# The row-of-C product of four states in sixteen: from VectorE, half by half, to GpSimd, in one piece

## The chip, the cores and the metric

The kernel runs on all 8 cores of one Trainium2 chip, one launch, no exchange between the cores. Its time is that of the slowest core, in device microseconds (us): 950.89 us, the median of 3 runs (950.18 to 954.0). Each core has TensorE (PE, matrix products into PSUM), VectorE (DVE), ScalarE (ACT), GpSimd (POOL, which reaches SBUF alone) and SyncE (SP, which issues the DMAs). Each engine works through its own list of instructions in order, and waits at an instruction until the semaphores named there have reached their values. So what stands behind a waiting instruction on the same engine waits too.

## The reference, cut to what matters

Two gated blocks follow each other. The first adds a Mamba block (times a gate) to x, the second a small attention (times another gate). The change is inside Mamba's recurrence:

```python
def step(h, inp):
    dt_t, B_t, C_t, x_t = inp
    dA = jnp.exp(dt_t[..., None] * A)
    h = dA * h + dt_t[..., None] * B_t[:, None, :] * x_t[..., None]
    y = jnp.sum(h * C_t[:, None, :], axis=-1)
    return (h, y)
```

There are 512 inner channels and 16 states a channel, so h has 16 numbers for each channel. For one state n the recurrence over the tokens is a scan, `h[t] = dA[t] * h[t-1] + drive[t]`, then every `h[t]` is multiplied by `C[t, n]` (the row of C of that state), and the sixteen products are added to y. Behind y come the gate by silu(z), the output projection, a feed-forward layer, and the second block: three pairs of linear layers with normalisation, and the attention.

## The kernel before, in words

Each core owns 256 tokens of each of two sequences. It first works out what all tokens ahead of its own leave in the states (that stage fills the span up to 677 us and is not touched), then treats its own tokens in two chunks of 128 tokens a sequence. Here the change lies. A name with a prime (`scan8a'`) is that of the second chunk, one without is of the first.

A step is one state n of one chunk, 0 to 15. Its data are 128 partitions by 1024 elements (4 groups of channels, 2 sequences, 128 tokens), in two halves a and b of 512 each. Per step:

- `exp` (ACT, L1235): the decays of one half into a PSUM tile called unit. There are three units, used in turn, so half k+3 takes the unit of half k, once that is released.
- `drive` (POOL, L1493, and a small addition at L1500 that puts in the carry of the chunk before): the product of wx with the row of B, both halves in one instruction, into one of two SBUF buffers. It waits until step n-2 has been scanned, since it writes over that step's drive.
- `scan` (DVE, L1687): the recurrence along the tokens, decays from the unit and drive from SBUF, written back over the unit.
- `hc` (DVE, L1695): the unit times the row of C, into one of two SBUF buffers named hc. It waits until the products of step n-2 have been summed.
- `clr` (DVE, L1703): sets the unit's first decay of each sequence back to zero, because the scan wrote over it. The zero is what starts the scan anew at each of a half's four segments.
- `out` (ACT, L1244): saves the unit's last column, the carry for the next chunk. It is what releases the unit to a later `exp`.
- `sum` (PE, L998): adds both halves of hc to y in PSUM.
- `rows` (SP, L1842): the next rows of B and C, by DMA, four buffers in turn.

In between, the same engines do the other work: of chunk 0 the fp4 layers of the gate (`ug`, `scale`, `round` on DVE, `j0in`, `j1in`, `j0out`, `j1out` on POOL), of chunk 1 in addition all that follows chunk 0's y (`op`, `x1`, `b0`, `h1`, the attention's `score`, `attn`, `cadd`), and of chunk 0 the preparation of chunk 1 (`conv`, `lg`, `dt`, `xscale'`, `xround'`, `log1'`, `log2'`, `wx'`). The order of all of them is written out by hand, one table an engine (`PE_TAIL`, `ACT_TAIL`, `DVE_TAIL`, `POOL_TAIL`, `SP_TAIL`). Nothing moves them at run time. After chunk 1's sixteenth step, y goes through everything behind it a second time with no other chunk beside it.

Of the kernel before, what the change touches and what calls it, by code (L numbers as in the profile page):

```python
# [74 lines left out]
NPROD = 2  # L75

# [60 lines left out]
    scan8b hc8a clr8a hc8b conv1' round1 scan9a clr8b scan9b hc9a clr9a hc9b clr9b scan10a scan10b hc10a clr10a
    scan11a scan11b hc10b hc11a clr10b hc11b clr11a lg' clr11b scan12a scan12b hc12a clr12a scan13a hc12b clr12b
    scan13b hc13a dt' hc13b clr13a scan14a hc14a clr13b clr14a scan14b hc14b scan15a xround' scan15b hc15a hc15b
    clr14b clr15a clr15b yg scan0a' hc0a' scan0b' clr0a' hc0b' clr0b' scan1a' scan1b' scan2a' hc1a' hc1b' clr1a'  # L140
    hc2a' clr1b' clr2a' scan2b' scan3a' op hc2b' clr2b' hc3a' scan3b' hc3b' ug0' clr3a' scan4a' scan4b' clr3b'
# [1 line left out]
    scan7a' hc6a' hc6b' clr6a' clr6b' scan7b' scan8a' x1 xadd hc7a' hc7b' clr7a' hc8a' x1s round1' scan8b' clr7b'
    clr8a' hc8b' clr8b' b0s scan9a' scan9b' hc9a' hc9b' clr9a' clr9b' scan10a' hc10a' scan10b' clr10a' scan11a'
    score scan11b' hc10b' hc11a' clr10b' clr11a' hc11b' h1 attn cadd scan12a' clr11b' scan12b' hc12a' hc12b'
    scan13a' clr12a' b1s hc13a' clr12b' scan13b' hc13b' scan14a' hc14a' clr13a' clr13b' clr14a' scan14b' hc14b'
# [2143 lines left out]
```

## Time and profile before

| | |
|---|---|
| time, median of 3 runs | 950.89 us |
| the profiled execution's own time | 959.75 us |
| its span, on the slowest core (core 6) | 958.0 us |
| spans of the eight cores in it | 937.0 to 958.0 us |
| first scan to last scan of the own tokens, on core 6 | 681.39 to 866.78 us |
| busy in the whole span: DVE, POOL, ACT, PE | 706.9, 610.6, 606.0, 691.1 us |

The page's timings are of one execution, on the slowest core. A row of the timeline has the start and the length in us, the engine, the line, the operation, the tile written and the tiles read, the shapes, how many instructions are merged in it, and in brackets how long the engine sat idle just before and what ended that. The end of a row is its start plus its length. Neighbouring instructions of DVE overlap by a tenth of a microsecond or so where the second does not need the first.

### The profile page before, as it was taken

What the parts mean: (1) busy time and instruction counts of PE and PEld (TensorE: products, weight loads), DVE (VectorE), ACT (ScalarE), POOL (GpSimd) and SP (SyncE); (2) the same over time, 40 slices, a digit from 0 to 9 for tenths busy, and PEclk for the clock granted to TensorE, in tenths of its full rate; (3) what the DMA queues carried; (4) which work ended last, traced back from release to release, by engine and by line L of the source; (5) the groups of instructions that cost most, each with busy time, mean ns of one, the idle gap of its engine ahead of it and who ended that gap; (6) DMA issues with size and microseconds to landing.
All of it is one profiled execution on the core that took longest, in us unless ns stands there. A gap on an engine that the chain in (4) does not pass through costs nothing. (4 is left out here: it accounts for less than half of the span.)

```text
span 958.0 us, 9002 instructions; the slowest of 8 cores (937.0 to 958.0 us)
## 1 busy us (share of the span) xinstructions
PE 691.1 (72%) x2016; PEld 376.3 (39%) x2016; DVE 706.9 (74%) x1713; ACT 606.0 (63%) x1156; POOL 610.6 (64%) x396
## 2 busy tenths in 40 slices
PE   1888756997997988979779771440446787686885
PEld 1544322443443433424334220220334566465653
DVE  1889675868948859978779699577799988794132
ACT  1026058788768779897877797577556776373322
POOL 2583089798577667987778775939765855660110
PEclk9997967885886877969979886665679699798988
DMA  7601321516212012111111111110111111110000
GB/s 184 191 1 40 100 80 39 126 49 183 48 39 69 29 40 68 39 49 39 48 39 40 50 41 44 32 30 20 66 55 43 58 29 61 33 45 1 1 0 22
DMA packets 43142, 51.98 MB, mean 54 GB/s; under 512 B 10374, under 2 KB 37442, under 8 KB 42962
## 3 DMA queue, kind: packets, MB, share of 16 engines
q1 hardware_dynamic: 41602, 51.03, 18.9%
q10 hardware_dynamic: 1488, 0.40, 0.3%
q14 instruction: 36, 0.29, 0.1%
q8 instruction: 16, 0.26, 0.1%
HBM read 50.59 MB, written 0.82 MB: 54 GB/s over the span
## 5 line engine op out<-in xcount | busy, mean ns | idle before, releaser
L718 POOL TENSOR_TENSOR pwb<-pdrive,pbrow 128x896 f32<-128x896 f32 x192 | 395.1, 2093 | 142.9 <-DVE pwb L919 79.1
L796 ACT ACTIVATE y_ps<-plater,aneg 128x448 f32<-128x448 f32 x342 | 207.8, 624 | 104.9 <-DVE pwb L919 101.2
L919 DVE SCALAR_TENSOR_TENSOR pwb<-y_ps,pwb 128x448 f32<-128x448 f32 x342 | 204.0, 620 | 70.9 <-ACT y_ps L796 51.9
L820 PE MATMUL bank<-pu,pconv 128*128 128x448 f32 x384 | 163.1, 584 | 3.6 <-POOL pu L701 3.6
L919 DVE SCALAR_TENSOR_TENSOR pwb<-unit,pwb 128x448 f32<-128x448 f32 x170 | 105.6, 621 | 24.7 <-ACT unit L796 16.0
L796 ACT ACTIVATE unit<-plater,aneg 128x448 f32<-128x448 f32 x170 | 105.9, 623 | 24.2 <-DVE pwb L919 18.7
L820 PEld LDWEIGHTS bank<-pu,pconv 128*128 128x128 f32 x384 | 77.9, 205 | 86.9 <-issue 81.6
L1493 POOL TENSOR_TENSOR drive<-wx,rows 128x1024 f32<-128x1024 f32 x32 | 76.0, 2376 | 36.5 <-DVE unit L1687 29.1
L654 PE MATMUL unit<-pxp,ident 16*128 16x448 f32 x64 | 43.1, 762 | 65.5 <-DVE pwb L910 65.5
L1687 DVE TENSOR_TENSOR_SCAN unit<-unit,drive 128x512 f32<-128x512 f32 x64 | 76.3, 1220 | 12.7 <-ACT unit L1235 10.0
L910 DVE TENSOR_TENSOR pwb<-pdrive,unit 128x896 f32<-128x896 f32 x64 | 69.2, 1081 | 9.6 <-issue 9.6
L1235 ACT ACTIVATE unit<-dt,aneg 128x254 f32<-128x254 f32 x128 | 54.5, 465 | 0.8
L998 PE MATMUL y_ps<-ident,hc 128*128 128x128 f32 x256 | 40.1, 313 | 20.6 <-DVE hc L1695 20.6
L820 PE MATMUL unit<-pu,pconv 128*128 128x448 f32 x128 | 52.1, 562 | 0.0
L840 PE MATMUL bank<-psoft,ident 128*128 128x448 f32 x96 | 51.6, 623 | 0.0
L654 PEld LDWEIGHTS unit<-pxp,ident 16*128 16x128 f32 x64 | 11.9, 231 | 89.2 <-issue 87.2
L998 PEld LDWEIGHTS y_ps<-ident,hc 128*128 128x128 f32 x256 | 34.2, 162 | 28.2 <-DVE hc L1695 24.6
L1695 DVE TENSOR_TENSOR hc<-unit,rows 128x512 f32<-128x512 f32 x64 | 42.8, 683 | 0.8
L840 PE MATMUL bank<-pdrive,ident 128*128 128x448 f32 x48 | 29.1, 694 | 19.2 <-ACT psoft L781 18.5
L831 PE MATMUL bank<-pxp,w_dt 16*128 16x448 f32 x48 | 33.5, 836 | 10.8 <-DVE pxp L881 10.4
L1244 ACT ACTIVATE carry<-unit 128x4 f32<-128x4 f32 x64 | 10.1, 169 | 45.4 <-DVE unit L1703 45.3
L820 PEld LDWEIGHTS unit<-pu,pconv 128*128 128x128 f32 x128 | 25.3, 197 | 25.5 <-issue 25.5
(306 smaller groups left out, 1269.6 us busy)
## 6 DMA issues: line engine op xcount, KB each, us to landing
pbrow<-before_rows SPq DMA_DIRECT2D x96, 224.0 KB, 3.1
rows<-rows_scratch SPq DMA_DIRECT2D x32, 256.0 KB, 3.3
px<-in_before_dram SPq DMA_DIRECT2D x13, 448.0 KB
w_f<-in_L_attn_ffn_w_dram SPq DMA_DIRECT2D x2, 1024.0 KB
w_l<-in_L_ffn_qweights_dram SPq DMA_DIRECT2D x1, 1536.0 KB, 8.7
lora_scale<-in_L_ffn_scales_dram SPq DMA_DIRECT2D x2, 768.0 KB, 7.8
w_in<-in_L_attn_in_proj_w_dram SPq DMA_DIRECT2D x2, 512.0 KB, 9.6
psoft<-in_L_attn_conv_w_dram SPq DMA_DIRECT2D x1, 1024.0 KB, 18.6
```

The lines of the kernel that those rows point to most:

```text
L654: nc.tensor.matmul(pwide[:, 0:BLK], ident[0:NS, n:n + 1].to_broadcast([NS, P]), pxp[k % 2][0:NS, :], start=True, stop=True).then_inc(b_pe, 1)
L718: nc.gpsimd.tensor_tensor(dst, w, row, ALU.mult).then_inc(b_wb_pool, 1)
L796: nc.scalar.activation(pdecay[q % NDEC][:, 0:BLK], plater[k % 2][:, g, 0:BLK], ACT.Exp, scale=aneg[:, g, n:n + 1]).then_inc(b_decay, 1)
L820: last = t.matmul(pbank[name, k][:, 0:BLK], pconv[:, j, tap, g * P:(g + 1) * P], pu[:, j, NTAP - 1 - tap:NTAP - 1 - tap + BLK], start=(j = ...
L840: last = t.matmul(pbank[f"dt{g}", k][:, 0:BLK], one[:, :], part, start=(n == 0), stop=(n == 3))
L910: v.tensor_tensor(*wb_operands(s), ALU.mult).then_inc(b_wb_dve, 1)
L919: v.scalar_tensor_tensor(pwb[s % NWB][:, j, :], pdecay[(2 * s + j) % NDEC][:, 0:BLK], 1.0, pwb[s % NWB][:, j, :], ALU.mult, ALU.mult, accu ...
L998: last = t.matmul(y_ps[j][:, g * P:(g + 1) * P], hc[n % NPROD][:, g * B + j, :], ident[:, :], start=False, stop=(n == NS - 1), is_transpos ...
L1235: last = a_.activation(u[:, k * TOK:(k + 1) * TOK].rearrange("p (b t) -> p b t", b=B)[:, :, 1:TC], dt[p][:, g, :].rearrange("p (b t) -> p ...
L1493: g_.tensor_tensor(drive[n % 2][:, :, :].rearrange("p (g b) t -> p g b t", b=B), wx[p][:, :, :].rearrange("p g (b t) -> p g b t", b=B), ro ...
L1687: v.tensor_tensor_scan(u[:, :], u[:, :], d, 0.0, ALU.mult, ALU.add).then_inc(S["scan_done"], 1)
L1695: v.tensor_tensor(hc[n % NPROD][:, 4 * half:4 * half + 4, :].rearrange("p (g b) t -> p g b t", b=B), unit_of(ch, n, half)[:, :].rearrange( ...
```

## The change

States 2, 6, 10 and 14 of either chunk (8 of 32 steps) are treated in another way. Their scan reads the unit as before, but writes into the hc buffer in SBUF. The unit's zeros stay, so there is no `clr`. `out` takes the carry from hc, and waits for the scan alone. One POOL instruction, `hcp`, of 128x1024, multiplies hc in place by the row of C; it waits until both halves have been scanned and both carries saved. `sum` and the DMA of the rows four steps later wait for `hcp` instead of `hc`. On ACT the `out` of half b of these states moves ahead by one to four places. The tables have `hcp2`, `hcp6`, `hcp10` and `hcp14` right behind `drive3`, `drive7`, `drive11` and `drive15`, in both chunks; the `hc` and `clr` of these states are gone from DVE's.

```diff
+POOL_HC = (2, 6, 10, 14)
...
-    drive1 drive2 fa' drive3 fix1 drive4 fb' j0in drive5 drive6 j0out drive7 drive8 j1in drive9 drive10 j1out
+    drive1 drive2 fa' drive3 hcp2 fix1 drive4 fb' j0in drive5 drive6 j0out drive7 hcp6 drive8 j1in drive9 drive10 j1out
...
+        def product_done(ch, n):
+
+            if n < 0:
+                ch, n = ch - 1, n + NS
+            if n in POOL_HC:
+                return at("drive_ready", ch, 2 * (n + 2) + POOL_HC.index(n) + 1)
+            return at("hc_done", ch, 2 * on_vector(n))
...
-                pe.wait_ge(*at("hc_done", ch, 2 * n + 2))
+                pe.wait_ge(*product_done(ch, n))
...
-                act.wait_ge(*at("unit_clear", ch, 2 * n + half + 1))
+                if n in POOL_HC:
+                    act.wait_ge(*at("scan_done", ch, 2 * n + half + 1))
+                    last = hc[n % NPROD][:, 4 * half:4 * half + 4, TC - 1]
+                else:
+                    act.wait_ge(*at("unit_clear", ch, 2 * on_vector(n) - 1 + half))
+                    last = unit_of(ch, n, half)[:, :].rearrange("p (s t) -> p s t", t=TC)[:, :, TC - 1]
...
+            elif name[:3] == "hcp":
+
+                n = int(name[3:])
+                pool.wait_ge(*at("scan_done", ch, 2 * n + 2))
+                pool.wait_ge(*at("carry_saved", ch, 2 * n + 2))
+                now = hc[n % NPROD][:, :, :].rearrange("p (g b) t -> p g b t", b=B)
+                g_.tensor_tensor(now, now, rows[n % NROWB][:, 1, :].rearrange("p (b t) -> p b t", b=B)[:, None, :, :]
+                                 .to_broadcast([P, DG, B, TC]), ALU.mult).then_inc(S["drive_ready"], 1)
...
-                v.tensor_tensor_scan(u[:, :], u[:, :], d, 0.0, ALU.mult, ALU.add).then_inc(S["scan_done"], 1)
+                h_out = u[:, :]
+                if n in POOL_HC:
+                    h_out = hc[n % NPROD][:, 4 * half:4 * half + 4, :].rearrange("p s t -> p (s t)")
+                    if half == 0:
+                        dve.wait_ge(*hc_free(ch, n))
+                v.tensor_tensor_scan(h_out, u[:, :], d, 0.0, ALU.mult, ALU.add).then_inc(S["scan_done"], 1)
...
-                sp.wait_ge(*at("hc_done", ch, 2 * (n + 1 - NROWB)))
+                sp.wait_ge(*product_done(ch, n - NROWB))
```

DVE's list at steps 6 to 8 of chunk 0, before (`scan6a` to `scan8a`; a scan is listed as SCALAR_TENSOR_TENSOR):

```order
L1687 SCALAR_TENSOR_TENSOR unit0<-unit0,drive 128x512
L1687 SCALAR_TENSOR_TENSOR unit1<-unit1,drive 128x512
L1695 TENSOR_TENSOR hc<-unit0,rows 128x512
L1703 MEMSET unit0 128x4
L1695 TENSOR_TENSOR hc<-unit1,rows 128x512
L1703 MEMSET unit1 128x4
L1687 SCALAR_TENSOR_TENSOR unit2<-unit2,drive 128x512
L1687 SCALAR_TENSOR_TENSOR unit0<-unit0,drive 128x512
L1687 SCALAR_TENSOR_TENSOR unit1<-unit1,drive 128x512
```

The same place of DVE's list now:

```order
L1724 SCALAR_TENSOR_TENSOR hc<-unit0,drive 128x512
L1724 SCALAR_TENSOR_TENSOR hc<-unit1,drive 128x512
L1724 SCALAR_TENSOR_TENSOR unit2<-unit2,drive 128x512
L1724 SCALAR_TENSOR_TENSOR unit0<-unit0,drive 128x512
L1724 SCALAR_TENSOR_TENSOR unit1<-unit1,drive 128x512
```

Two products and two clears are gone, and five scans (6a, 6b, 7a, 7b, 8a) now stand in a row.

POOL's list from `drive11` to `log2'` of chunk 0, before (L1573 is `xin'`, the two of wide are `log1'` and `log2'`):

```order
L1493 TENSOR_TENSOR drive<-wx,rows 128x1024
L1500 TENSOR_TENSOR drive<-drive,fix 128x8
L1573 TENSOR_TENSOR q<-xn,x_rcp 128x512
L1493 TENSOR_TENSOR drive<-wx,rows 128x1024
L1500 TENSOR_TENSOR drive<-drive,fix 128x8
L1493 TENSOR_TENSOR drive<-wx,rows 128x1024
L1500 TENSOR_TENSOR drive<-drive,fix 128x8
L1555 TENSOR_TENSOR wide<-wx,wide 128x1024
L1560 TENSOR_TENSOR wide<-wide,dt 128x1024
```

The same place of POOL's list now:

```order
L1517 TENSOR_TENSOR drive<-wx,rows 128x1024
L1524 TENSOR_TENSOR drive<-drive,fix 128x8
L1532 TENSOR_TENSOR hc<-hc,rows 128x1024
L1605 TENSOR_TENSOR q<-xn,x_rcp 128x512
L1517 TENSOR_TENSOR drive<-wx,rows 128x1024
L1524 TENSOR_TENSOR drive<-drive,fix 128x8
L1517 TENSOR_TENSOR drive<-wx,rows 128x1024
L1524 TENSOR_TENSOR drive<-drive,fix 128x8
L1587 TENSOR_TENSOR wide<-wx,wide 128x1024
L1592 TENSOR_TENSOR wide<-wide,dt 128x1024
```

The product of state 10 (L1532) stands ahead of `xin'` and `drive12`.

POOL's list from `drive3'` to `drive5'` of chunk 1, before (L1513 is `fix1'`, the four of op_sm are `op`, the statistics of the norm behind chunk 0's output projection):

```order
L1493 TENSOR_TENSOR drive<-wx,rows 128x1024
L1500 TENSOR_TENSOR drive<-drive,fix 128x8
L1513 TENSOR_TENSOR fix<-first,carry 128x64
L1493 TENSOR_TENSOR drive<-wx,rows 128x1024
L1500 TENSOR_TENSOR drive<-drive,fix 128x8
L1473 TENSOR_TENSOR op_sm<-op_mv,epsc 128x2
L1475 TENSOR_TENSOR op_sm<-op_sm,mhalf 128x2
L1477 TENSOR_TENSOR op_sm<-op_mv,op_sm 128x2
L1479 TENSOR_TENSOR op_sm<-op_sm,mone 128x2
L1493 TENSOR_TENSOR drive<-wx,rows 128x1024
```

The same place of POOL's list now:

```order
L1517 TENSOR_TENSOR drive<-wx,rows 128x1024
L1524 TENSOR_TENSOR drive<-drive,fix 128x8
L1532 TENSOR_TENSOR hc<-hc,rows 128x1024
L1545 TENSOR_TENSOR fix<-first,carry 128x64
L1517 TENSOR_TENSOR drive<-wx,rows 128x1024
L1524 TENSOR_TENSOR drive<-drive,fix 128x8
L1497 TENSOR_TENSOR op_sm<-op_mv,epsc 128x2
L1499 TENSOR_TENSOR op_sm<-op_sm,mhalf 128x2
L1501 TENSOR_TENSOR op_sm<-op_mv,op_sm 128x2
L1503 TENSOR_TENSOR op_sm<-op_sm,mone 128x2
L1517 TENSOR_TENSOR drive<-wx,rows 128x1024
```

The product of state 2 stands ahead of `fix1'`, `drive4'` and `op`.

## Rows read from the trace of the kernel before

**Rows 1.** Busy us of PE, PEld, DVE, ACT, POOL in the scans' stretch.

```profile
677.00:867.00 190.00, 130.61 (x626) 99.74 (x626) 167.50 (x291) 120.28 (x288) 119.95 (x113) 0.85 0.15 48
```

**Rows 2.** The scan's line L1687: whom DVE waited for, then who waited for it.

```profile
  POOL drive L1500: 2.5, 1
...
  POOL drive L1493: 29.1, 14
```

**Rows 3.** Groups by form: count, then busy us, mean ns, idle before.

```profile
L1506 POOL TENSOR_TENSOR wx<-dt,xc 128x1024 f32<-128x1024 f32 x2 | 4.7, 2356 | 1.5 <-DVE dt L1735 1.5
...
L897 DVE TENSOR_TENSOR_SCAN plater<-pones,plater,bank 128x448 f32<-128x448 f32 x18 | 20.5, 1138 | 0.0
```

**Rows 4.** Timeline of POOL, then of DVE, at `drive4` and `scan4a`.

```profile
697.02 0.21 POOL L1500 TENSOR_TENSOR drive<-drive,fix 128x8 f32<-128x8 f32 x1
...
700.88 2.34 DVE L1687 TENSOR_TENSOR_SCAN unit<-unit,drive 128x512 f32<-128x512 f32 x2
```

**Rows 5.** Timeline of DVE, then of POOL, at steps 6 to 8 of chunk 0.

```profile
717.69 2.34 DVE L1687 TENSOR_TENSOR_SCAN unit<-unit,drive 128x512 f32<-128x512 f32 x2
719.94 1.40 DVE L1695 TENSOR_TENSOR hc<-unit,rows 128x512 f32<-128x512 f32 x2
...
721.45 3.46 DVE L1687 TENSOR_TENSOR_SCAN unit<-unit,drive 128x512 f32<-128x512 f32 x3
...
720.17 2.36 POOL L1493 TENSOR_TENSOR drive<-wx,rows 128x1024 f32<-128x1024 f32 x1 [4.25 <-DVE unit L1687]
722.61 0.21 POOL L1500 TENSOR_TENSOR drive<-drive,fix 128x8 f32<-128x8 f32 x1
```

**Rows 6.** Timeline of ACT, POOL and DVE from step 10 of chunk 0 on.

```profile
743.61 0.87 ACT L1235 ACTIVATE unit<-dt,aneg 128x254 f32<-128x254 f32 x2
...
741.56 1.06 POOL L1573 TENSOR_TENSOR q<-xn,x_rcp 128x512 f32<-128x512 f32 x1
742.74 2.35 POOL L1493 TENSOR_TENSOR drive<-wx,rows 128x1024 f32<-128x1024 f32 x1
...
749.89 2.35 DVE L1687 TENSOR_TENSOR_SCAN unit<-unit,drive 128x512 f32<-128x512 f32 x2 [0.76 <-ACT unit L1235]
...
758.25 1.22 DVE L1687 TENSOR_TENSOR_SCAN unit<-unit,drive 128x512 f32<-128x512 f32 x1
...
762.12 1.22 DVE L1687 TENSOR_TENSOR_SCAN unit<-unit,drive 128x512 f32<-128x512 f32 x1
```

**Rows 7.** Timeline of DVE and POOL at `xround'` and `drive0'`.

```profile
764.16 2.72 DVE L1670 TENSOR_TENSOR q<-q 128x512 f32<-128x512 f32 x1
766.91 0.69 DVE L1672 TENSOR_TENSOR q<-q 128x512 f32<-128x512 f32 x1
...
763.79 2.54 POOL L1493 TENSOR_TENSOR drive<-wx,rows 128x1024 f32<-128x1024 f32 x1
```

**Rows 8.** Timeline of DVE, POOL and ACT, `scan2b'` to `scan4a'`.

```profile
783.86 2.35 DVE L1687 TENSOR_TENSOR_SCAN unit<-unit,drive 128x512 f32<-128x512 f32 x2 [1.71 <-ACT unit L1235]
...
788.00 0.20 POOL L1473 TENSOR_TENSOR op_sm<-op_mv,epsc 128x2 f32<-128x2 f32 x1
...
784.95 0.87 ACT L1235 ACTIVATE unit<-dt,aneg 128x254 f32<-128x254 f32 x2
...
789.65 1.09 ACT L1213 ACTIVATE hx<-s,op_sm 128x256 f32<-128x256 f32 x2 [0.87 <-POOL op_sm L1479]
...
793.38 2.35 DVE L1687 TENSOR_TENSOR_SCAN unit<-unit,drive 128x512 f32<-128x512 f32 x2 [1.34 <-ACT unit L1235]
```

**Rows 9.** Timeline of DVE and POOL at steps 6 to 8 of chunk 1.

```profile
812.38 3.46 DVE L1687 TENSOR_TENSOR_SCAN unit<-unit,drive 128x512 f32<-128x512 f32 x3 [2.51 <-ACT unit L1235]
...
818.23 2.35 DVE L1687 TENSOR_TENSOR_SCAN unit<-unit,drive 128x512 f32<-128x512 f32 x2 [1.07 <-ACT unit L1235]
...
811.29 1.39 POOL L1573 TENSOR_TENSOR q<-hq,j_rcp 128x704 f32<-128x704 f32 x1
```

**Rows 10.** Timeline of DVE at `scan14b'`.

```profile
861.69 1.23 DVE L1687 TENSOR_TENSOR_SCAN unit<-unit,drive 128x512 f32<-128x512 f32 x1 [1.07 <-ACT unit L1235]
```

More of the change, by code:

```diff
@@ L133 @@
     | | | f | | | | | | conv0 | | | conv1 | | | | | | | | | | | | xscale lg | | | dt | | | | | xround scan0a hc0a
-    scan0b hc0b clr0a scan1a clr0b hc1a scan1b clr1a hc1b f' clr1b scan2a hc2a clr2a scan2b hc2b scan3a scan3b clr2b
+    scan0b hc0b clr0a scan1a clr0b hc1a scan1b clr1a hc1b f' clr1b scan2a scan2b scan3a scan3b
     hc3a clr3a hc3b ug0 clr3b scale0 scan4a scan4b ug1 hc4a clr4a hc4b clr4b round0 scan5a hc5a scan5b hc5b clr5a
-    scale1 clr5b xscale' scan6a scan6b hc6a clr6a hc6b clr6b scan7a scan7b scan8a hc7a clr7a conv0' hc7b clr7b
@@ L137 @@
[L137 to L141, printed above, removed]
@@ L142 @@
-    scale0' hc4a' clr4a' ug1' round0' hc4b' scale1' clr4b' scan5a' scan5b' hc5a' hc5b' clr5a' clr5b' scan6a' scan6b'
[L143 to L146, printed above, removed]
@@ L147 @@
-    scan15a' clr14b' hc15a' clr15a' scan15b' hc15b' yg' clr15b' op' h2 b2s x1' xadd' x1s' b0s' score' h1' attn'
+    scale1 clr5b xscale' scan6a scan6b scan7a scan7b scan8a hc7a clr7a conv0' hc7b clr7b
+    scan8b hc8a clr8a hc8b conv1' round1 scan9a clr8b scan9b hc9a clr9a hc9b clr9b scan10a scan10b
+    scan11a scan11b hc11a hc11b clr11a lg' clr11b scan12a scan12b hc12a clr12a scan13a hc12b clr12b
+    scan13b hc13a dt' hc13b clr13a scan14a clr13b scan14b scan15a xround' scan15b hc15a hc15b
+     clr15a clr15b yg scan0a' hc0a' scan0b' clr0a' hc0b' clr0b' scan1a' scan1b' scan2a' hc1a' hc1b' clr1a'
+     clr1b' scan2b' scan3a' op hc3a' scan3b' hc3b' ug0' clr3a' scan4a' scan4b' clr3b'
@@ new lines @@
+    scale0' hc4a' clr4a' ug1' round0' hc4b' scale1' clr4b' scan5a' scan5b' hc5a' hc5b' clr5a' clr5b' scan6a' scan6b'
+    scan7a' scan7b' scan8a' x1 xadd hc7a' hc7b' clr7a' hc8a' x1s round1' scan8b' clr7b'
+    clr8a' hc8b' clr8b' b0s scan9a' scan9b' hc9a' hc9b' clr9a' clr9b' scan10a' scan10b' scan11a'
+    score scan11b' hc11a' clr11a' hc11b' h1 attn cadd scan12a' clr11b' scan12b' hc12a' hc12b'
+    scan13a' clr12a' b1s hc13a' clr12b' scan13b' hc13b' scan14a' clr13a' clr13b' scan14b'
+    scan15a' hc15a' clr15a' scan15b' hc15b' yg' clr15b' op' h2 b2s x1' xadd' x1s' b0s' score' h1' attn'
@@ L151 @@
     | | | | fa | fb | | | | | | | | | | | | | | | | | | | | | | log1 log2 | wx | | | | xin arg fix0 drive0 xout
-    drive1 drive2 fa' drive3 fix1 drive4 fb' j0in drive5 drive6 j0out drive7 drive8 j1in drive9 drive10 j1out
-    drive11 xin' drive12 drive13 log1' log2' drive14 arg' drive15 wx' fix0' drive0' xout' drive1' drive2' drive3'
-    fix1' drive4' op drive5' s0b j0in' drive6' j0out' drive7' j1in' drive8' x1 drive9' drive10' j1out' diff hb0 b0
-    drive11' drive12' drive13' drive14' b1 drive15' hb1 op' hb2 s0b' b2 x1' hb0' diff' b0' b1' hb1' hb2' b2'
+    drive1 drive2 fa' drive3 hcp2 fix1 drive4 fb' j0in drive5 drive6 j0out drive7 hcp6 drive8 j1in drive9 drive10 j1out
+    drive11 hcp10 xin' drive12 drive13 log1' log2' drive14 arg' drive15 hcp14 wx' fix0' drive0' xout' drive1' drive2' drive3' hcp2'
+    fix1' drive4' op drive5' s0b j0in' drive6' j0out' drive7' hcp6' j1in' drive8' x1 drive9' drive10' j1out' diff hb0 b0
+    drive11' hcp10' drive12' drive13' drive14' b1 drive15' hcp14' hb1 op' hb2 s0b' b2 x1' hb0' diff' b0' b1' hb1' hb2' b2'
 """
@@ L418, in unit_of, with drive_made, on_vector, hc_free @@
             return unit[((ch * NS + n) * 2 + half) % NUNIT]
+        def drive_made(ch, n):
+            return at("drive_ready", ch, 2 * n + 2 + sum(m + 1 < n for m in POOL_HC))
+        def on_vector(n):
+            return sum(m not in POOL_HC for m in range(n + 1))
+        def product_done(ch, n):
[4 more added lines that the diff above has]
+            return at("hc_done", ch, 2 * on_vector(n))
+        def hc_free(ch, n):
+            return at("y_summed", ch, n + 2 - NPROD) if n >= NPROD else at("y_summed", ch - 1, NS + n + 2 - NPROD)
         def rows_in(ch, n):
@@ L1701, in dve_step @@
                 n, half = int(name[3:-1]), "ab".index(name[-1])
[L1702 removed]
+                dve.wait_ge(*at("hc_done", ch, 2 * on_vector(n) - 1 + half))
                 v.memset(unit_of(ch, n, half)[:, :].rearrange("p (s t) -> p s t", t=TC)[:, :, 0], 0.0)\
```

28 lines of the change are left out of this document (12 added, 16 removed).

## The prediction, made before the result was known

> **What bounds the kernel now.** I read the busy time of the stretch that the change touches first, then the waits of the scan's line, then the timelines of DVE, POOL and ACT side by side, step for step. In the 190 us of the own tokens' scans DVE is busy for 167.50 us and POOL for 119.95 [rows 1]. So DVE sets the pace, and POOL has 70 us to spare. But these are sums. The second view tells when POOL's work falls due: fourteen times, for 29.1 us in all, POOL stood idle at a drive until DVE had finished a scan, while DVE waited for a drive once, 2.5 us at the very first scan [rows 2]. Most drives therefore start the moment `scan` n-2 ends, and they are ready before `scan` n needs them. What counts for this change is how much earlier, because `hcp` of state n also starts when `scan` n has ended, and stands on POOL ahead of `drive` n+2. The reader should take from the rows the distance between the end of a drive and the start of its scan; the rest of the working compares that with what now comes in between.
>
> **What is removed.** A pair of products and its clears takes DVE 1.5 us: `hc6a` starts at 719.94, the next scan at 721.45 [rows 5]. Eight pairs are 12 us, at most.
>
> **What is added.** Eight POOL instructions of 128x1024. The trace has none that works in place on hc, but two with as many elements of SBUF on both sides, 2.36 us each [rows 3], and the drive with its row broadcast the same way takes as long [rows 5]. I take 2.4 with the start. The scan now writes SBUF instead of PSUM. An earlier scan does that, 1.14 us for 448 elements [rows 3], which is 1.30 for 512 against 1.22 [rows 10]; at most 0.1 more on 16 scans, 1.3 us, and by the same distance it could be less. I take nothing. The `out` of these states waits for less than before, and it must run before `hcp`.
>
> **Step by step.** Times are those of the old trace, and each term is the lateness that the place adds to what DVE then has.
>
> Step 2, chunk 0: `drive4` is ready at 697.23 and its scan starts at 700.88 [rows 4]. `hcp2` takes 2.4 of these 3.6 us. Its cover holds, but `scan3a` now waits for `drive3`, so nothing is won either. I take 0; without the cover it would be what is missing from 2.4.
>
> Step 6, chunk 0: `drive8` is ready at 722.82 (722.61 + 0.21). `scan8a` is the last of the three scans that end at 724.91 (721.45 + 3.46), so it starts 1.2 earlier, at 723.71: 0.9 us is spare [rows 5]. Now `hcp6` begins at about 720.3, behind `scan6b` (end 720.03) and its `out`, and ends at 722.7. `drive8` ends at 725.4 (2.36, 0.21 and gaps [rows 5]). `scan8a` starts at 725.4 instead of 723.71: +1.7. The 1.5 us that DVE won are spent in front of it, and `hc7a`, the convolution and `scan8b` are queued behind it. PE's `sum6` waits as long, with chunk 1's `xi1'` behind it, which the convolution needs only later.
>
> Steps 10 to 15, chunk 0: `exp11b` ends at 744.48 and `out10b` stands behind it on ACT [rows 6], so `hcp10` runs from 744.7 to 747.1. Behind it on POOL are `xin'` (1.06) and `drive12`, which ran at 741.56 and 742.74 [rows 6]; `drive12` now ends at 750.8 against `scan12a` at 749.89. From there POOL has no slack: `drive13`, `log1'`, `log2'`, `drive14` are 9.9 us more (four of 2.36 and two small additions), so `scan14a` starts at 760.7, not 758.25. Part is given back, since no products of state 14 follow on DVE. At `scan15a` (762.12 before) I am left with 1.7. That is the low end of this term.
> Then come collisions. `L1670` lasted 2.72 us while its like lasted 0.69, and its end lies just behind that of `drive0'`, 766.33 [rows 7]: with both inputs in SBUF it stood still for 2.0 us while POOL's instruction ran. Now `hcp14`, `wx'` and `drive0'` are all queued when the four instructions of `xround'` come, where one met one before, and `drive14` starts as `dt'` is released. That is three more meetings, 2.0 each: 7.7 at the high end. I take two, 5.7, as it is the one row of its kind and shows POOL slipping in between two instructions of DVE.
>
> Steps 2' to 4', chunk 1: `op` waited for nothing but its statistics and began at 788.00; ACT's `opn` followed at 789.65, and `exp4a'` stands behind it, which `scan4a'` at 793.38 waited for [rows 8]. Now `exp3b'` ends at 785.82, `out2b'` at 786.0, `hcp2'` at 788.5, `fix1'` at 788.8, `drive4'` at 791.4, and only then `op` begins: +3.4, with a few hundredths from the longer list on ACT +3.5. DVE has nothing to put in between, and PE's feed-forward layer hangs on the same norm. Of the two products that it no longer has one lay beside the wait of 1.71. On SP the rows of state 6 now wait for `hcp2'`, and those of state 5 are issued behind them; it ends about when the old product of half b did, so I cost that at nothing.
>
> Steps 6' to 8': the scans of 6a', 6b', 7a' start at 812.38 and end at 815.84. `scan6b'` ends at 814.73, so `hcp6'` ends at 817.4. `j1in'` (1.39), which ran at 811.29, is behind it, then `drive8'`, to 821.4. `scan8a'` started at 819.36, the second of the pair at 818.23 [rows 9]: +2.1. The 1.07 that `scan7b'` waited for ACT is won and lost again.
>
> Step 10': one product of 0.7 leaves DVE's path; two small instructions of `score` come to lie beside `hcp10'` and `drive12'`. From -0.7 to +3.3 with two collisions; I take one, +1.3.
>
> Step 14': `exp14b'` waited behind `hc14a'`, and DVE 1.07 for it [rows 10]. This and the products go, about 2 us, but `sum14'` then waits for `hcp14'`, which ends some 3 us after `scan14b'`. From -2.0 to 0; I take -1.0.
>
> Sum: 1.7 + 5.7 + 3.5 + 2.1 + 1.3 - 1.0 = +13.3 us; from the low ends 6.3, from the high ends 18.3. What follows chunk 1's last scan runs alone and moves along in full. On the profiled execution's 959.75 us this is 1.39%; on the median of 950.89, **964 us**.
>
> **The rivals.**
> Queue without collisions: one place alone speaks for them [rows 7], and moved instructions may miss each other. Then 1.7 + 1.7 + 3.5 + 2.1 - 0.7 - 1.0 = 7.3, 958 us.
> Every meeting blocks: all four of `xround'` and `dt'`, and both of `score`: 1.7 + 7.7 + 3.5 + 2.1 + 3.3 - 1.0 = 17.3, 968 us. The one row has POOL winning the gap between two DVE instructions; whether it always does the trace can't tell. The Trainium skill (SBUF — State Buffer, Who interferes with whom) says that an instruction of VectorE with two inputs in SBUF and one of GpSimd that reads SBUF share a port pair, and whoever starts first holds it to its end. By that rule this would be the case, and the row agrees with it (2.72 us against 0.69).
> Hidden product, the other side: POOL's 70 spare us take the eight products, and DVE keeps its win. The mechanism is that `hcp` fits between the end of a drive and the next scan; it decides wherever the spare time exceeds 2.4 us. For it speaks DVE's busy share and step 2. If it held at all eight, less the two wins that lie beside waits [rows 8, 9], 12 - 3 = 9 us, 942 us. Against it stand 0.9 us at `scan8a` and the queue at `op`.
> Half and half: `drive8`, `op` and `drive8'` are late as computed, but DVE's freed 12 us are used elsewhere more than I see, and the collisions that are there now (2.0 at `xround'`) go. Then +1 to +3, about 953 us.
>
> **How the numbers follow.** Forecast with some collisions 0.46; queue alone 0.27; every meeting 0.10; half and half 0.11; hidden 0.06. For 8 times in 10 the range reaches from 953 to 970: it takes in the forecast's own ends (957 to 969), the queue, and half of the half-and-half case; below it I leave 0.12, above 0.08. The forecast's side alone, all cases of lateness, is 957 to 970. What a measurement can tell from no change is about 0.5%, 4.75 us: faster (below 946.1) 0.06, within 0.12, slower (above 955.6) 0.82.
>
> **What would show it.** In the new profile DVE should stand idle about 3 us for POOL ahead of `scan8a`, some 4 us more than before ahead of `scan4a'`, with ACT's `opn` waiting for `op`, and about 4 us ahead of `scan8a'`. The group of `hcp` should be 8 at 2.36 us. `scan12a`, `scan14a`, `scan15a` should wait for POOL, and two of the four instructions of `xround'` should last over 2 us. From the first scan to the last the stretch should be 13 us longer, and what follows as long as before. I am wrong if DVE's waits for POOL stay under 3 us in all, if `op` starts as early as before, or if the stretch is shorter.

## The result, and the profile after

The changed kernel takes **960.94 us** (median of 4 runs, 959.22 to 963.27) against 951.52 us for the kernel before (4 runs): a ratio of 1.0114, 95% interval 1.0079 to 1.0148 (the quotient of the two medians, 1.0099, lies inside it). It is slower by about 1%. Predicted were 964 us, 13 more than before; measured are 9.4 more. In a few executions, whatever the kernel, one die ran at a lower granted clock and the time was some per cent longer; the times, medians and ratios here are of the others.

The two profiled executions alone would not have shown it: 959.75 us before, 959.22 after, spans of 958.0 and 957.4 us. The reason lies ahead of the stretch that was changed. On core 6, the slowest of the execution before, the first scan starts at 681.4 us; on core 7, the slowest after, at 665.6. So I count everything from the first scan. From there to the end of the last scan it is 185.4 us before and 201.4 after (+16.0), and on all eight cores 185.2 to 185.9 against 201.1 to 201.7. What follows the last scan takes 91.1 to 91.3 us before, 88.7 to 89.1 after (90.4 on core 7).

First the busy times of the stretch, cut as [rows 1] is, from 4.39 us ahead of the first scan to 0.22 behind the last. The columns are the length, then PE, PEld, DVE, ACT, POOL, the granted clock, the DMA share and GB/s.

```profile
661.25:867.21 205.96, 134.37 (x619) 105.05 (x620) 167.18 (x259) 120.49 (x288) 138.40 (x121) 0.81 0.14 45
```

DVE has 32 instructions less (259 for 291) and is as busy as before (167.18 for 167.50): what the products no longer take, other instructions take longer, since the profile counts an instruction that stands still as busy. POOL is busy 18.5 us more. Next the scan's line, now L1724, against [rows 2], and the group of the products:

```profile
L1724 DVE TENSOR_TENSOR_SCAN unit<-unit,drive x48: 1200/1222/1232, 665.6 to 865.8; 128x512 f32<-128x512 f32 x48
L1724 DVE TENSOR_TENSOR_SCAN hc<-unit,drive x16: 1196/1223/1224, 674.1 to 862.6; 128x512 f32<-128x512 f32 x16
its engine sat idle before it (us, times) until:
  ACT unit L1255: 12.0, 6
  POOL drive L1524: 10.7, 5
...
  POOL drive L1517: 19.5, 10
...
L1532 POOL TENSOR_TENSOR hc<-hc,rows x8: 2341/2346/2358, 679.1 to 864.7; 128x1024 f32<-128x1024 f32 x8
```

A scan into SBUF takes 1223 ns, one into PSUM 1222: writing to the other memory costs nothing. DVE now waits for POOL's drives five times, for 10.7 us; before it was once, 2.5 us. The product takes 2.35 us.

Now the places. Step 6 of chunk 0, POOL and then DVE, against [rows 5]:

```profile
704.92 2.34 POOL L1532 TENSOR_TENSOR hc<-hc,rows 128x1024 f32<-128x1024 f32 x1 [4.51 <-ACT carry L1269]
707.22 2.35 POOL L1517 TENSOR_TENSOR drive<-wx,rows 128x1024 f32<-128x1024 f32 x1
...
709.89 1.23 DVE L1724 TENSOR_TENSOR_SCAN unit<-unit,drive 128x512 f32<-128x512 f32 x1 [3.09 <-POOL drive L1524]
```

`hcp6` runs first, `drive8` behind it, and DVE stands for 3.09 us ahead of `scan8a`. The next fence has steps 2' to 4' of chunk 1, POOL, ACT and DVE, against [rows 8]:

```profile
780.42 2.36 POOL L1532 TENSOR_TENSOR hc<-hc,rows 128x1024 f32<-128x1024 f32 x1 [4.66 <-ACT carry L1269]
...
783.01 2.36 POOL L1517 TENSOR_TENSOR drive<-wx,rows 128x1024 f32<-128x1024 f32 x1
...
785.60 0.19 POOL L1497 TENSOR_TENSOR op_sm<-op_mv,epsc 128x2 f32<-128x2 f32 x1
...
787.24 1.10 ACT L1233 ACTIVATE hx<-s,op_sm 128x256 f32<-128x256 f32 x2 [5.19 <-POOL op_sm L1503]
...
790.97 1.23 DVE L1724 TENSOR_TENSOR_SCAN unit<-unit,drive 128x512 f32<-128x512 f32 x1 [5.47 <-ACT unit L1255]
```

`hcp2'`, `drive4'`, and only then `op`; ACT stands 5.19 us for it, and DVE 5.47 us for ACT's `exp4a'`. It was 1.34 before. Steps 6' to 8', POOL and DVE, against [rows 9]:

```profile
812.70 2.35 POOL L1532 TENSOR_TENSOR hc<-hc,rows 128x1024 f32<-128x1024 f32 x1 [3.77 <-ACT carry L1269]
815.01 1.38 POOL L1605 TENSOR_TENSOR q<-hq,j_rcp 128x704 f32<-128x704 f32 x1
816.36 2.34 POOL L1517 TENSOR_TENSOR drive<-wx,rows 128x1024 f32<-128x1024 f32 x1
...
819.02 1.23 DVE L1724 TENSOR_TENSOR_SCAN unit<-unit,drive 128x512 f32<-128x512 f32 x1 [4.43 <-POOL drive L1524]
```

Last, steps 10 to 15 of chunk 0: first the five instructions of DVE that are held, and one that is not (`lg'`, `dt'`, the four of `xround'`), then what POOL does at `xround'`; against [rows 6, 7]:

```profile
734.74 2.52 DVE L1766 TENSOR_SCALAR wide<-wx 128x1024 f32<-128x1024 f32 x1 [1.33 <-ACT wx L1344]
...
744.75 3.27 DVE L1771 TENSOR_TENSOR dt<-wide 128x1024 f32<-128x1024 f32 x1 [0.69 <-POOL wide L1592]
...
752.48 2.42 DVE L1697 TENSOR_SCALAR q<-q 128x512 int32<-128x512 int32 x1
754.93 2.46 DVE L1700 TENSOR_SCALAR q<-q 128x512 f32<-128x512 f32 x1
757.42 0.69 DVE L1702 TENSOR_TENSOR q<-q 128x512 f32<-128x512 f32 x1
758.14 2.71 DVE L1704 TENSOR_TENSOR q<-q 128x512 f32<-128x512 f32 x1
...
752.26 2.35 POOL L1532 TENSOR_TENSOR hc<-hc,rows 128x1024 f32<-128x1024 f32 x1 [0.96 <-ACT carry L1269]
754.57 2.53 POOL L1538 TENSOR_TENSOR wx<-dt,xc 128x1024 f32<-128x1024 f32 x1
757.06 0.50 POOL L1545 TENSOR_TENSOR fix<-first,carry 128x64 f32<-128x64 f32 x1
757.52 2.78 POOL L1517 TENSOR_TENSOR drive<-wx,rows 128x1024 f32<-128x1024 f32 x1
```

Before, `xround'` met POOL once, at `drive0'`. Now its first instruction ends 0.3 us behind `hcp14`, the second 0.3 behind `wx'`, the fourth 0.55 behind `drive0'`; only the third slips through.

### The profile page after: what moved, and what is told of

Same layout as the page of the kernel before. It is cut to its first block and busy times, and to the rows that moved or that the text cites. A ratio compares the mean times of both kernels' runs of the same rounds, so it can differ in the third digit from the quotient of the medians.

```text
span 957.4 us, 8978 instructions; the slowest of 8 cores (952.2 to 957.4 us)
## 1 busy us (share of the span) xinstructions
PE 668.3 (70%) x2016; PEld 372.9 (39%) x2016; DVE 706.4 (74%) x1681; ACT 608.0 (64%) x1156; POOL 629.6 (66%) x404
## 5 line engine op out<-in xcount | busy, mean ns | idle before, releaser
L840 PE MATMUL bank<-pu,pconv 128*128 128x448 f32 x384 | 152.3, 552 | 3.6 <-POOL pu L721 3.6
L840 PEld LDWEIGHTS bank<-pu,pconv 128*128 128x128 f32 x384 | 73.6, 194 | 80.5 <-issue 75.3
L674 PE MATMUL unit<-pxp,ident 16*128 16x448 f32 x64 | 41.1, 728 | 67.4 <-DVE pwb L930 67.4
L1724 DVE TENSOR_TENSOR_SCAN unit<-unit,drive 128x512 f32<-128x512 f32 x48 | 57.5, 1220 | 17.6 <-POOL drive L1524 10.7
L1018 PE MATMUL y_ps<-ident,hc 128*128 128x128 f32 x256 | 43.1, 331 | 30.8 <-DVE hc L1731 20.8
L1018 PEld LDWEIGHTS y_ps<-ident,hc 128*128 128x128 f32 x256 | 37.6, 173 | 37.8 <-DVE hc L1731 23.5
L840 PE MATMUL unit<-pu,pconv 128*128 128x448 f32 x128 | 49.4, 538 | 0.0
L860 PE MATMUL bank<-psoft,ident 128*128 128x448 f32 x96 | 49.1, 596 | 0.0
L851 PE MATMUL bank<-pxp,w_dt 16*128 16x448 f32 x48 | 33.6, 839 | 12.3 <-DVE pxp L901 11.8
L1269 ACT ACTIVATE carry<-unit 128x4 f32<-128x4 f32 x48 | 7.9, 171 | 46.4 <-DVE unit L1739 46.3
L1532 POOL TENSOR_TENSOR hc<-hc,rows 128x1024 f32<-128x1024 f32 x8 | 18.8, 2347 | 22.1 <-ACT carry L1269 22.1
## 6 DMA issues: line engine op xcount, KB each, us to landing
psoft<-in_L_attn_conv_w_dram SPq DMA_DIRECT2D x1, 1024.0 KB, 18.5
```

The source lines that it names most:

```text
L674: nc.tensor.matmul(pwide[:, 0:BLK], ident[0:NS, n:n + 1].to_broadcast([NS, P]), pxp[k % 2][0:NS, :], start=True, stop=True).then_inc(b_pe, 1)
L840: last = t.matmul(pbank[name, k][:, 0:BLK], pconv[:, j, tap, g * P:(g + 1) * P], pu[:, j, NTAP - 1 - tap:NTAP - 1 - tap + BLK], start=(j = ...
L851: last = t.matmul(pbank[name, k][:, 0:BLK], w_dt[32:48, g * P:(g + 1) * P], pxp[k % 2][32:48, :], start=True, stop=True)
L860: last = t.matmul(pbank[f"dt{g}", k][:, 0:BLK], one[:, :], part, start=(n == 0), stop=(n == 3))
L1018: last = t.matmul(y_ps[j][:, g * P:(g + 1) * P], hc[n % NPROD][:, g * B + j, :], ident[:, :], start=False, stop=(n == NS - 1), is_transpos ...
L1724: v.tensor_tensor_scan(h_out, u[:, :], d, 0.0, ALU.mult, ALU.add).then_inc(S["scan_done"], 1)
```

## The experiments

"Late" is the start of a scan counted from the first scan, less the same in the kernel before; the table has the slowest core of each profiled execution, and the last row is the end of the last scan. In the changed kernel the cores agree within 0.7 us; where they part in an experiment, the text says so. The experiments start from the changed kernel; they count GpSimd's semaphore by each instruction's place in the table of the order, and differ otherwise in the lines shown.

| late, us | changed | e1 | e2 | e3 | e4 | e5 | e6 | e7 | e8 | e9 | e10 |
|---|---|---|---|---|---|---|---|---|---|---|---|
| scan8a | 1.9 | -0.7 | 1.9 | -0.6 | 1.9 | -0.2 | 1.9 | 0.4 | -0.9 | -0.9 | -0.9 |
| scan12a | 3.2 | -0.7 | 3.2 | 0.9 | 2.5 | 0.1 | 3.2 | 1.0 | -0.4 | -0.4 | -0.4 |
| scan0a' | 9.6 | 2.4 | 9.6 | 7.3 | 6.6 | 0.0 | 6.0 | 1.5 | -0.4 | -0.4 | -0.4 |
| scan4a' | 13.3 | 3.9 | 9.6 | 10.6 | 9.9 | 0.0 | 9.3 | 1.5 | -0.2 | -0.2 | -0.2 |
| scan8a' | 15.4 | 3.7 | 11.5 | 8.7 | 11.8 | -1.8 | 11.3 | -0.4 | -1.7 | -2.0 | -2.0 |
| scan12a' | 17.4 | 5.6 | 13.8 | 10.8 | 14.1 | -0.1 | 12.9 | 0.1 | 2.1 | -0.3 | 2.0 |
| last, end | 16.0 | 4.1 | 12.3 | 9.4 | 12.6 | -1.5 | 12.3 | -1.4 | 0.6 | -1.5 | 2.0 |

**e1: a thin product.**

```
-g_.tensor_tensor(now, now, row, ALU.mult)
+g_.tensor_tensor(now[:, :, :, 0:1], now[:, :, :, 0:1], row[:, :, :, 0:1], ALU.mult)
```

> GpSimd's product of states 2, 6, 10 and 14 stays where it stands, with its waits, but multiplies one of the 128 columns of each sequence (8 elements of a partition for 1024); the rest of the product is left out. 'Late' is the start of a scan counted from the first scan, less the same in the kernel before; the changed kernel has scan8a late by 1.9 us, scan0a' by 9.6, scan4a' by 13.4, scan8a' by 15.4, and the last scan by 16.0. Theory A (the time is that of the product in GpSimd's queue, 2.35 us each, ahead of the next drive): an instruction of about 0.25 us takes its place, so 2.1 us go at each product that counts: scan8a late by -0.2, scan0a' by 3 to 5 (from 9.6), scan4a' 2.1 more than scan0a' would give with 3.8 less 2.1 = 1.7 in that term, last scan late by 3 to 6. Theory B (the time is in VectorE's instructions that stand still beside GpSimd's): drives and wx' meet VectorE as before, only meetings with the product go (two or three of 2.0): last scan late by 10 to 12. Theory C (the scan that writes SBUF, or the out that reads it, costs): no change, late by 16.

Measured: the thin product takes 0.22 us and stands in the same places behind the same waits. The last scan is late by 4.1 on the slowest core and by 2.5 to 2.7 on the other seven. So 12 to 13 of the 16 us hang on the product's length: theory A, not C, and not B alone. A thin product shortens the queue and its own meetings with VectorE together; e2, e4 and e6 part the two. Of what is left 3.1 us come between `scan13a` and `scan0a'`. There, DVE and then POOL:

```profile
747.72 3.28 DVE L1786 TENSOR_TENSOR dt<-wide 128x1024 f32<-128x1024 f32 x1
...
755.45 2.58 DVE L1712 TENSOR_SCALAR q<-q 128x512 int32<-128x512 int32 x1
758.06 0.43 DVE L1715 TENSOR_SCALAR q<-q 128x512 f32<-128x512 f32 x1
...
755.40 2.34 POOL L1553 TENSOR_TENSOR wx<-dt,xc 128x1024 f32<-128x1024 f32 x1
```

With nothing of the product in the way `wx'` meets the first instruction of `xround'`: later places on POOL make meetings of their own, with work that was there before.

**e2: op first.**

```
-drive3' hcp2' fix1' drive4' op drive5'        -rows6' rows5'
+drive3' fix1' drive4' op hcp2' drive5'        +rows5' rows6'
```

> In chunk 1 alone the product of state 2 stands behind the small operations of the output norm (op) on GpSimd, no longer ahead of drive4'; and SP issues the rows of state 5 ahead of those of state 6, which wait for this product. Theory A: op begins when its statistics are there, 3.5 us earlier; scan4a' is late by 9.9 instead of 13.4, and the last scan by 12.2 instead of 16.0, if nothing gives it back. Theory B (meetings): VectorE meets nothing at op, so scan4a' stays late by 13.4. A third way: GpSimd's product now lies ahead of drive5', and scan5a' comes later by up to 2.4, so that half of it goes again.

Measured: `scan4a'` late by 9.6, as late as `scan0a'`; the last by 12.3. The whole term of 3.7 us goes and nothing gives it back: theory A. The third way did not come.

**e3: state 6 behind its drive.**

```
-hcp6 drive8      -hcp6' j1in' drive8'      -sum5 sum6 xi1' z0'
+drive8 hcp6      +j1in' drive8' hcp6'      +sum5 xi1' z0' sum6
```

> The product of state 6 stands behind drive8 on GpSimd in both chunks (in chunk 1 behind j1in' and drive8'), and on TensorE the sum of state 6 behind xi1' and z0', which the convolution waits for. Theory A: drive8 and drive8' start when the scans of state 6 end. scan8a is late by 0 or less instead of 1.9, scan8a' follows scan7b' at once: about 4 us earlier than in the changed kernel by the two steps together (late by 11 to 12 instead of 15.4), last scan late by about 12. Theory B: a product moved still meets the same number of VectorE's instructions: last scan late by 15 to 17. Price that A could miss: the products end 2.4 us later, and hc8a waits for the sum of state 6; that has 8 us of room.

Measured: `scan8a` as A has it (-0.6), but `scan8a'` late by 8.7, not 11 to 12: 6.7 us gained, not 4. 4.0 of them come at the steps 6' to 8' (from `scan4a'` on), where only 2.1 were lost. The change has a gain there too, which was hidden: `scan7b'` starts 2.5 us earlier against its neighbour `scan7a'` in every kernel that has state 6 of chunk 1 on POOL. The two products of state 6 that stood between them (1.4 us with their clears) are gone, and so is the wait of 1.07 us for `exp7b'`, which stands behind `out6a'` on ACT. With the drive first, it stays.

**e4: state 10 behind its drive.**

```
-drive11 hcp10 xin' drive12 drive13
+drive11 xin' drive12 hcp10 drive13
```

> In chunk 0 alone the product of state 10 stands behind xin' and drive12 on GpSimd, ahead of drive13. Theory A (queue): drive12 ends about 5 us earlier, and scan12a is late by 0.5 to 1 instead of 3.2; the steps 12 to 15 come earlier by 2.4 or less, since drive13 is behind the product now. Theory B (meetings): VectorE's lg' at its place runs beside whatever GpSimd does then, drive13 in place of drive12, and takes 2.5 us as before; scan12a stays late by 3, scan0a' by 9.6.

Measured: `scan12a` late by 2.5 (B was nearer), `scan0a'` by 6.6 (A: 3.0 us earlier, a little more than its 2.4). Both are needed: at `lg'` it is a meeting that holds DVE, whichever of POOL's instructions stands there,

```profile
737.22 2.06 DVE L1778 TENSOR_SCALAR wide<-wx 128x1024 f32<-128x1024 f32 x1 [1.32 <-ACT wx L1356]
...
736.38 2.35 POOL L1529 TENSOR_TENSOR drive<-wx,rows 128x1024 f32<-128x1024 f32 x1
```

(DVE, then POOL's `drive13`; 0.69 us in the kernel before). Behind it the shorter queue counts: counted from the first scan POOL begins `drive14` 3.0 us earlier than in the changed kernel, so `dt'` no longer waits for `log2'` (0.69) and takes 1.71 us in place of 3.27.

**e5: no product at all.**

```
-pe.wait_ge(*product_done(ch, n))          (the sum of a state on GpSimd)
+pe.wait_ge(*at("carry_saved", ch, 2 * n + 2))
-hcp2, hcp6, hcp10, hcp14 in the order of both chunks
```

> The change with GpSimd's eight products taken out (this part of the computation is left out): the sum of such a state waits for its two outs alone, nothing comes into GpSimd's queue, VectorE has eight pairs of products and clears less. It shows what VectorE's freed 12 us are worth when nobody pays for them. Theory A1: VectorE sets the pace, as its busy share says (167.5 of 190 us): the last scan is late by -9 (12 less two pairs that lay beside waits). Theory A2: at most of the eight places the chain over ScalarE, TensorE and GpSimd's other work keeps the pace, and the freed time turns into waiting: with the thin product the last scan was late by +2.6, of which 8 times 0.25 of queue and three meetings are GpSimd's; so here late by 0 to -3, scan0a' by about -1 to 0, scan4a' no earlier than scan0a'.

Measured: `scan0a'` late by 0.0, the last scan by -1.5 (-1.5 to -5.3 over the cores). In time it is 947.05 us in its one run. The stretch, cut as [rows 1] is:

```profile
667.38:855.84 188.46, 135.53 (x626) 102.45 (x626) 158.23 (x259) 119.84 (x288) 119.63 (x113) 0.82 0.16 49
```

DVE is busy 9.3 us less than before, and the stretch is 1.5 us shorter. Theory A2: what VectorE is spared turns into waiting. From the first scan to the end of the last DVE's waits grow from 16.6 to 24.7 us: those for the drives by 4.3, those for TensorE by 3.7, those for ScalarE by 0.1.

But the cores part here, most of all behind `scan8a'`. The last scan is late by -5.1 to -5.3 on cores 0, 3 and 5, and by -1.5 to -2.9 on the other five. Core 0, then core 6, in the 4 us from the start of `v1` on (four matmuls of the attention, ahead of those on TensorE that `h1` waits for):

```profile
822.90:826.90 4.00, 4.00 (x20) 3.17 (x21) 3.45 (x8) 3.96 (x8) 2.71 (x3) 1.00 0.01 4
...
832.71:836.71 4.00, 4.00 (x13) 2.94 (x14) 3.33 (x7) 3.96 (x8) 2.71 (x3) 0.60 0.02 4
```

On the three cores the granted clock was 1.00 there, on the five 0.60 to 0.62; the same parts the slowest core of e1 (0.62) from its other seven (1.00). So the 1.5 us hold a loss that goes with TensorE's clock: with the eight products left out and the orders as they are, the scans win between 1.5 and 5.3 us, where the busy time promised 9.

**e6: state 14 of chunk 0 given back.** On ACT `out14b` stands behind `gatem` again, as in the kernel before.

```
-drive15 hcp14 wx' fix0' drive0'      -scan14a clr13b scan14b scan15a xround'
+drive15 wx' fix0' drive0'            +scan14a hc14a clr13b clr14a scan14b hc14b scan15a xround'
```

> One of the eight products is given back: state 14 of chunk 0 is multiplied and cleared by VectorE again, as in the kernel before; the other seven stay on GpSimd. It tells what the meetings at xround' cost. Theory A with meetings (as in the prediction): xround' meets wx' and drive0' only, not the product as well; two of its four instructions are free again (-2.0 each), the products of state 14 cost VectorE up to 1.5: scan15b late by 5 to 6.5 (from 8.95), the last scan by 12 to 13.5. Rival: GpSimd's queue is full there anyway, and wx' and drive0' come up to meet the instructions that the product met: scan15b late by 8 to 10, the last scan by 15 to 17.

Measured: `scan15b` late by 6.0, the last by 12.3: as A has it. `xround'` on DVE:

```profile
761.45 0.41 DVE L1709 TENSOR_SCALAR q<-q 128x512 int32<-128x512 int32 x1
761.89 0.43 DVE L1712 TENSOR_SCALAR q<-q 128x512 f32<-128x512 f32 x1
762.35 2.73 DVE L1714 TENSOR_TENSOR q<-q 128x512 f32<-128x512 f32 x1
765.11 0.69 DVE L1716 TENSOR_TENSOR q<-q 128x512 f32<-128x512 f32 x1
```

One meeting, with `drive0'`, as in [rows 7]. One product of 2.35 us, itself behind `drive15`, had cost two more meetings of 2.0 us. DVE gets two products and two clears more, and is 3.6 us earlier at `scan0a'`.

**e7: seven products behind their drives.** The moves of e2, e3, e4 and e6 in one, and `hcp2` behind `drive4`, `hcp10'` behind `drive12'`.

> A version made of the parts: state 2, 6 and 10 of both chunks are multiplied on GpSimd behind drive4, drive8, drive12 (in chunk 1 behind op, behind drive8', behind drive12'), state 14 in chunk 1 alone. If the terms add up: 16.0 less 3.7 (op first), less 6.6 (state 6), less 3.4 (state 10 of chunk 0), less about 3 (state 14 of chunk 0): last scan late by -0.7, between -3 and +2. If the products merely push the next drive late instead (drive13, drive5'), the parts do not add up: late by +3 or more.

Measured: late by -1.4 at the end, inside what the sum of the parts gives; 944.53 us in its one run.

**e8: three products.** State 6 of both chunks behind the drives, state 14 of chunk 1; the rest on VectorE.

> A version with the change only where the runs show room: state 6 of both chunks, behind drive8 and drive8', and state 14 of chunk 1 on GpSimd; the other five products on VectorE as in the kernel before. Expected from the runs: scan9a late by -0.3 (state 6 of chunk 0), -2 more at the steps 6' to 8' less 0.8 given back at scan9a', -1.5 at 14': last scan late by -3 (-4 to -1.5). On the time that is 0.2 to 0.4 %, 946 to 949 where the kernel before takes 950; what comes before the first scan varies by more than that from core to core, so the comparison may show no difference. Rival: the chain ahead of scan9a' (norm x1, the matmuls of b0) does not depend on the scans and takes the -2 back: last scan late by -1 to -2.

Measured: 944.63 us (10 runs) against 948.97 for the kernel before (12 runs), a ratio of 0.996, 95% interval 0.994 to 0.9981: faster by 0.4%. But the step to it missed, and so did the rival: up to `scan8a'` as expected (-1.7), then late by 2.1 at `scan12a'`, on six of the eight cores by about as much, and at the last scan by 0.6 where -3 was expected. On core 1 it is -2.4 and -3.9, on core 2 0.5 and -1.0. One row of PE tells core 7 from core 1, the four matmuls of `v1`; behind it the windows from there on:

```profile
829.54 2.08 PE L1204 MATMUL bank<-w_qkv,ops 128*128 128x256 f32 x4 [2.64 <-DVE prod L1856]
...
822.60 1.13 PE L1204 MATMUL bank<-w_qkv,ops 128*128 128x256 f32 x4 [1.75 <-DVE prod L1856]
...
829.54:833.60 4.06, 4.06 (x11) 2.91 (x12) 3.96 (x9) 3.97 (x8) 2.77 (x3) 0.50 0.01 4
...
822.60:826.20 3.60, 3.60 (x17) 2.86 (x18) 3.56 (x9) 3.56 (x8) 2.31 (x3) 1.00 0.02 5
```

On core 7 TensorE stood still for 2.64 us ahead of them and then had a granted clock of 0.50 (1.2 GHz), on core 1 for 1.75 us and had 1.00 (2.4 GHz). Core 1 loses nothing between `scan8a'` and `scan12a'`, core 7 loses 3.8 us: at half the clock the chain took back more than was won. How long TensorE had stood still does not decide it by itself. In the kernel before it was 1.92 to 2.09 us, with a mean clock of 1.00 over the 4 us from `v1` on, on every core, in the changed one 1.88 to 1.90 with 0.57 to 0.62 on every core, and core 2 of e10 had 2.46 us and 1.00. What does, no run here shows.

**e9: five products.** As e8, and states 2 (behind `op`) and 10 (behind `drive12'`) of chunk 1.

> A version that joins what paid: in chunk 0 state 6 alone is multiplied on GpSimd, behind drive8; in chunk 1 states 2 (behind op), 6 (behind drive8'), 10 (behind drive12') and 14. If the parts add up as measured: -0.3 to scan0a' (as with three states), then -2.9 in chunk 1 (as in the version with all behind): last scan late by -3.2, -4 to -2, on every core; with what follows 2 us shorter, the time is 942 to 944.5, 0.5 to 0.7 % below the kernel before. Rival: state 10 of chunk 1 costs at score what the three-state version lost there to TensorE's chain; then no faster than that one (944.6).

Measured: 944.45 us (11 runs) against 947.86 (17 runs), ratio 0.9949, 95% interval 0.9929 to 0.997: faster than the kernel before by 0.3 to 0.7%. In the scans it wins 1.5, not 3.2: the parts do not add up, and against e8 it is no faster that could be told, as the rival said. Most of what is missing goes between `scan8a'` and `scan12a'`, where e9 loses 1.7 us and e7, from which the parts were taken, 0.5. From `v1` on the granted clock was 0.57 to 0.60 on all cores of e9, and 1.00 on all cores of e7. That the clock alone makes the difference is not shown.

**e10: state 6 alone.**

> Only state 6 (of both chunks, behind drive8 and drive8') is multiplied on GpSimd; state 14 of chunk 1 is back on VectorE, as in the kernel before. It asks what made the part behind the last scan 2 us shorter in every changed kernel so far (87 to 90 us against 91.1 to 91.3). Theory T1: state 14 did: its sum comes late and stands directly ahead of sum15' and the matmuls with w_ao, so TensorE comes to these from work and not from 2.8 us of idleness; then the part behind the last scan is 91 +- 0.5 again, and the last scan comes 1.5 us later than with three states. Theory T2: it is a matter of which granted clock the execution happens to have there: 87 to 90 again.

Measured: behind the last scan 88.4 to 89.0 us, without state 14 too. T1 falls. The last scan comes 1.4 us later than in e8, so that is about what state 14 of chunk 1 is worth. For T2 speak the windows from the end of the last scan on, for the kernel before, e10 and e8:

```profile
866.78:957.96 91.18, 67.22 (x254) 49.33 (x254) 23.88 (x62) 25.35 (x46) 11.76 (x15) 0.84 0.02 6
...
856.12:945.08 88.96, 64.91 (x254) 47.78 (x254) 23.88 (x62) 25.25 (x46) 11.73 (x15) 0.87 0.02 6
...
853.94:941.06 87.12, 63.74 (x262) 47.14 (x262) 23.89 (x63) 26.14 (x46) 13.03 (x17) 0.89 0.02 6
```

DVE works as long in all three; TensorE's busy time falls by 2.3 and 3.5 us as its granted clock rises. On all eight cores of before the part takes 91.1 to 91.3 us at 0.84, on every core of every other kernel 87.1 to 90.5 at 0.85 to 0.89. Why the clock was lower in the one profiled execution of before stays open. In e8's own profile all that its six late cores gain lies here (87.1 to 87.2 us), and none of it in the scans.

## Why the prediction came out as it did

| term, us | predicted | measured |
|---|---|---|
| step 6, chunk 0 | +1.7 | +1.9 |
| steps 10 to 15, chunk 0 | +5.7 | +7.7 |
| 2' to 4' | +3.5 | +3.7 |
| 6' to 8' | +2.1 | +2.1 |
| 10' | +1.3 | +2.0 |
| 14' | -1.0 | -1.5 |
| sum to the last scan | +13.3 | +16.0 |
| behind the last scan | 0 | -0.8, on the other cores about -2.3 |

**The queue was read rightly.** `scan8a`, `op` and `drive8'` came as late as computed, each behind the product and the drive that the rows of before put there, and e2 and e3 take the lateness away by changing the order alone. A row that has the end of a drive and the start of its scan is enough for this.

**Steps 10 to 15 were mis-sized, and for another reason.** I had 1.7 for the queue and two meetings of 2.0. DVE's waits for POOL are only 0.9, 0.7 ahead of `dt'` and 0.2 ahead of `scan15a`; with those for ACT and TensorE its waits grow by 2.4 (5.25 for 2.89). The meetings added are four: `lg'` 1.8 (2.52 for 0.69), which I had not seen at all, `dt'` 2.1 (3.27 for 1.21), and two at `xround'`, 4.0, where now three instructions last over 2 us and not two. Against these 10.3 us DVE has four products and their clears less, 2.6. The rival in which every meeting blocks has the same 7.7, but partly by luck: it put 1.7 on the queue, did not have `lg'`, and one of the four of `xround'` slipped through. The step that failed is that of counting half of the meetings: beside a full queue of POOL nearly every one came. Of `scan12a`, `scan14a` and `scan15a`, which I had waiting for POOL, only the last one did, for 0.22 us: the others stand behind held instructions of their own engine, which the profile counts as busy.

**"DVE sets the pace" was wrong**, and with it the price of the hidden product (9 us, 942 us). 167.50 us of 190 busy looked like a bound. e5 shows the same work without the products: 9.3 us less busy, 1.5 us shorter, 5.3 on the core that won most. In the kernel before, DVE waits for ACT ten times ahead of a scan, a row of the view of [rows 2] that I passed over:

```profile
  ACT unit L1235: 10.0, 10
```

Where DVE waits for another engine, finishing sooner buys nothing: in e5 9.3 us less of work came with 8.1 us more of waiting. That the change could not win I had reasoned from its queue, when it had little to win in the first place.

**10' and 14'.** 10' has a meeting (a `TENSOR_SCALAR` of `score`, 1.22 us for 0.18) and a second at `attn` (0.90 for 0.18); TensorE came later too. I had counted one. The lower granted clock behind `v1` (0.57 for 1.00) need not be in this term: e3 had 1.00 there, and its slowest core took 33.3 us from `scan8a'` to `scan12a'`, as here 33.2 (31.2 before). At 14' the gain was half a microsecond larger.

**Two errors cancel.** 16.0 in the scans and -2.3 behind them are 13.7 on most cores, close to my 13.3. That the sum came out is luck: it holds a mis-sized term and one that I had put at nothing. "What follows chunk 1's last scan moves along in full" failed: TensorE's eight matmuls with w_ao took 3.62 us before and 2.35 after, and the granted clock of the whole part was 0.84 before and 0.86 to 0.87 after. The time is that of the slowest core, which also has the spread ahead of the first scan: the median core's span rose by 14.1 us (955.5 in the four runs of after, 941.4 in twelve later ones of before), the slowest one's by 12.2 (959.2 for 947.0). Why the slowest core rose by less, no run here explains. The 9.4 us of the result are smaller still because its four runs of before were slower than those twelve (951.52 for 948.97).

## What to carry to other kernels

Before work is moved to an idle engine, ask what stands behind it in that engine's queue and who waits for that: the same product cost 2 us ahead of `drive8'` and won 2 behind it. Test what the relieved engine's time is worth by leaving the work out; a busy share of 88% was no bound. Count every instruction of VectorE that can be held by GpSimd's, at its new place, at the full price of about 2 us beside an instruction of 2.35. And look at TensorE's granted clock before a gain or a loss of a few microseconds is put down to the change.
